# Reordering ScalarE, VectorE and GpSimd work in the mixer of a fused layer

**Trace summary.** One profiled execution on the slowest core, in us unless ns is written; L12 is line 12 of the kernel. 1 busy time (PEld: TensorE's weight loads), 2 busy tenths in 40 slices (PEclk: granted clock), 3 DMA queues, 4 the chain that ended last, 5 costly groups with the idle time before them and its releaser, 6 DMA issues.

```text
span 1105.3 us, 15494 instructions
## 1 busy us (share of the span) xinstructions
PE 1039.5 (94%) x5074; PEld 856.1 (77%) x5074; DVE 721.7 (65%) x1402; ACT 483.1 (44%) x849; POOL 657.9 (60%) x615
## 2 busy tenths in 40 slices
PE   5799999987898999999999999999999999999995
PEld 4677877865777888878888888888888778888884
DVE  6777777768855554786466556855566585666645
ACT  4577777665733333542233345422334432334320
POOL 6443543525957776763877766739776535876500
PEclk9899999989899999999999999999999999999998
DMA  5110111212312334753533349454335734334733
GB/s 191 40 38 22 58 57 38 77 39 67 105 58 96 112 106 154 251 175 126 169 108 114 115 151 327 151 173 132 114 115 188 250 124 134 115 115 141 259 101 118
DMA packets 68038, 138.83 MB, mean 126 GB/s; under 512 B 7680, under 2 KB 14080, under 8 KB 67840
## 3 DMA queue, kind: packets, MB, share of 16 engines
q1 hardware_dynamic: 67968, 137.95, 37.1%
HBM read 99.12 MB, written 38.80 MB: 125 GB/s over the span
## 4 chain that ended last, share of the span: by engine, by line
PE 48%; DVE 4%; POOL 2%; DMA 2%; ACT 1%; issue 1%; SPq 0%; DVEq 0%; ACTq 0%
PE bank L833 29%; PE bank L907 6%; PE bank L908 6%; PE bank L909 6%; DVE a_lo L1563 1%; DMA dn_raw<-in_w_dn 1%; POOL slot_lo L1832 1%; POOL hf_lo L1857 1%; DMA out<-res 1%; DVE xf L1532 0%; DMA slot_raw<-in_w_gu 0%; PE bank L825 0%; DVE x L1543 0%; ACT hf_hi L1146 0%; DVE res L1627 0%
## 5 line engine op out<-in xcount | busy, mean ns | idle before, releaser
L1832 POOL TENSOR_TENSOR slot_lo<-slot_raw,slot_hi 128x448 fp32r<-128x448 f32 x196 | 223.8, 1174 | 110.8 <-ACT slot_hi L1115 110.7
L833 PE MATMUL bank<-hf_hi,slot_hi 128*128 128x512 f32 x700 | 275.1, 393 | 5.3 <-issue 4.9
L833 PE MATMUL bank<-hf_hi,slot_lo 128*128 128x512 f32 x700 | 273.2, 390 | 0.0
L833 PE MATMUL bank<-hf_lo,slot_hi 128*128 128x512 f32 x700 | 273.2, 390 | 0.0
L907 PE MATMUL bank<-dn_hi,a_hi 128*128 128x512 f32 x400 | 157.9, 395 | 4.8 <-DVE a_lo L1563 4.8
L833 PEld LDWEIGHTS bank<-hf_hi,slot_hi 128*128 128x128 f32 x700 | 131.8, 188 | 36.5 <-issue 6.2
L1563 DVE TENSOR_TENSOR a_lo<-araw,a_hi 128x512 fp32r<-128x512 f32 x100 | 106.9, 1080 | 79.7 <-ACT a_hi L1157 79.6
L908 PE MATMUL bank<-dn_lo,a_hi 128*128 128x512 f32 x400 | 156.4, 391 | 0.0
L909 PE MATMUL bank<-dn_hi,a_lo 128*128 128x512 f32 x400 | 156.2, 391 | 0.0
L833 PEld LDWEIGHTS bank<-hf_hi,slot_lo 128*128 128x128 f32 x700 | 131.8, 188 | 27.8
L833 PEld LDWEIGHTS bank<-hf_lo,slot_hi 128*128 128x128 f32 x700 | 131.7, 188 | 27.4 <-issue 0.5
(11 more groups left out here) (161 smaller groups left out, 1928.5 us busy)
## 6 DMA issues: line engine op xcount, KB each, us to landing
act_scratch<-prod SPq DMA_DIRECT2D x50, 512.0 KB, 2.9
araw<-act_scratch SPq DMA_DIRECT2D x100, 256.0 KB, 3.3
slot_raw<-in_w_gu SPq DMA_DIRECT2D x50, 384.0 KB, 3.9
dn_raw<-in_w_dn SPq DMA_DIRECT2D x50, 256.0 KB, 5.2
a<-in_w_gu SPq DMA_DIRECT2D x50, 128.0 KB, 3.3
xin<-in_x SPq DMA_DIRECT2D x16, 256.0 KB, 2.7
xres<-in_x SPq DMA_DIRECT2D x16, 256.0 KB, 2.6
h_scratch<-h1b SPq DMA_DIRECT2D x16, 256.0 KB, 3.0
```

The source lines that it names most:

```text
L833: mm = nc.tensor.matmul(psum[:], w[slot][:, wb, k, :], h[:, xb, k, :], start=start and k == 0 and i == 0, stop=k == 1 and i == 2, skip_gro ...
L1832: G.tensor_tensor(lo[:, part], w[:, part], hi[:, part].bitcast(F32), ALU.subtract).then_inc(wt_lo, 1)
```

**Old kernel.**

| what | value |
| --- | --- |
| median of three runs | 1108.57 us (1108.39 to 1109.72) |
| profiled execution: its own time, its span | 1107.01 us, 1105.3 us |
| TensorE matmul busy over the span | 1039.5 us (94%) |
| VectorE, ScalarE, GpSimd busy | 721.7, 483.1, 657.9 us |
| TensorE busy, granted clock, 20 to 40 us | 12.54 us, 0.94 |
| TensorE busy, granted clock, 60 to 80 us | 20.00 us, 1.00 |
| TensorE busy, granted clock, 220 to 240 us | 16.28 us, 0.83 |
| TensorE busy, granted clock, 260 to 280 us | 14.46 us, 0.83 |

**Computes.**

```python
zxbcdt = x @ w_in.T                       # 2048 x 1284
z, xs, Bs, Cs, dt = split(zxbcdt)
xBC = silu(conv4(concat(xs, Bs, Cs)) + conv_b)
dt = softplus(dt + dt_bias);  a = dt * -exp(A_log)
cs = cumsum(a, within a chunk of 128)
att = (C B^T) * tril(exp(cs_q - cs_k))    # per head, 4 heads
Yd = att @ (x * dt)
states, prev = scan over chunks with exp(cs)
Y = Yd + C prev exp(cs) + D * x
h = res + (Y * silu(z)) @ w_out.T
# then: h + mlp(rmsnorm(h)), layernorm(x + h), layernorm(x + ffn(x))
```

**Modification.** In the projection ScalarE evacuates columns ahead of the silus that it used to do between them, and copies the decays of chunk 1 (`late`) in front of the first silu and no longer behind the square sums. In tile 0's second part all evacuations come in front of all silus. ScalarE also rounds the z columns of the input weights and the output weights, which GpSimd did. VectorE computes `y_lo` of chunk 0 behind the taps of columns 4 and 5, and in the other slot adds the residual in front of the remaining softplus steps and of one normalization. GpSimd makes its decay products in front of a low part in tile 6, where one low part of weights moves too.

```diff
@@ ScalarE: projection
                     evacuate(i, 2)
+                    evacuate(i, 3)
+                    late()
                     conv_silu(i, 0)
-                    evacuate(i, 3)
                     conv_silu(i, 1)
+                elif i.first == 0 and i.j is None:
+                    for m in range(PART0, MT):
+                        evacuate(i, m)
+                    for m in range(2, CONV_G):
+                        conv_silu(i, m)
                 else:
...
                     meanwhile()
+                    evacuate(i, 7)
                     conv_silu(i, 2)
-                    evacuate(i, 7)
+                    evacuate(i, 8)
                     conv_silu(i, 3)
-                    evacuate(i, 8)
                     evacuate(i, 9)
@@ ScalarE: mixer_slot
                 def late():
+                    if c == 0:
+                        decay_inputs(i, 1, parity(i))
+                        return
                     if here == NT1 - 2:
                         high_of_pair(0, 2)
                     decay_inputs(i.next(), 0, 1 - parity(i))
-                    if here == NT1 - 2:
-                        high_of_weights(0)
...
-                if c < CPT - 1:
-                    decay_inputs(i, c + 1, parity(i))
                 load_exp_table(i.of(CPT, c + 1))
...
                         square_h1(i, 0)
+                        high_of_weights(0)
                         high_of_sums(0, 1)
@@ ScalarE: start
+            for k in range(KT):
+                act.wait_ge(raw_z_k[k], 16)
+                nc.scalar.activation(win_hi[:, k, 0:COL_XBC], raw_in[:, k, 0:COL_XBC],
+                                     ACT.Copy).then_inc(wz_hi_ready, 1)
+
+            def out_weights():
+                sum_squares(Tile(1))
+                act.wait_ge(raw_out_in, 16)
+                for h in range(H):
+                    nc.scalar.activation(wout_hi[:, h, :], raw_out[:, h, :], ACT.Copy).then_inc(wout_hi_ready, 1)
+
-            projection(Tile(0), 0, lambda: sum_squares(Tile(1)))
+            projection(Tile(0), 0, late=out_weights)
@@ VectorE: mixer_slot, chunk 0
                     softplus_start(i.next())
+                    if here == NT1 - 2:
+                        normalize_pair(0, 1)
...
                     conv_pair(i.next(), 0, soft.step)
-                    if here == NT1 - 2:
-                        normalize_pair(0, 1)
                     conv_pair(i.next(), 2, small_steps)
+                    if not start:
+                        add_residual(prev, pc)
                     soft.rest()
                     if root is not None:
                         root.rest()
                         normalize_pair(0, 0)
-                    if not start:
-                        add_residual(prev, pc)
@@ VectorE: mixer_slot, chunk 1
-                    y_low(prev, pc)
...
                     conv_pair(i.next(), PART0, root_steps if ahead else lambda: None)
+                    y_low(prev, pc)
@@ GpSimd: mixer_slot
-                if low is not None:
-                    low_of_sums(0, low)
                 if c < CPT - 1:
                     decay_inputs(i, c + 1, b)
                 else:
                     decay_inputs(i.next(), 0, 1 - b)
+                if low is not None:
+                    low_of_sums(0, low)
@@ GpSimd: start and tile 6
-                G.tensor_tensor(win_hi[:, k, z_cols], raw_in[:, k, z_cols], one[:].to_broadcast([P, COL_XBC]),
-                                ALU.mult).then_inc(wz_hi_ready, 1)
...
-                G.tensor_tensor(wout_hi[:, h, :], raw_out[:, h, :], one[:].to_broadcast([P, DM]),
-                                ALU.mult).then_inc(wout_hi_ready, 1)
...
             third_sum(0, 1)
+            low_of_weights(0)
             mixer_slot(Tile(NT1 - 2), 1, (NT1 - 2) % 2, low=1)
             third_sum(0, 2)
-            low_of_weights(0)
```

**Estimate beforehand.** TensorE was taken to bound the mixer, the first 345 us, with its waits to be won. Gains 2 + 2.4 + 6 + 4 = 14.4 us less 3 for `y_lo`, net about 11: 1098 us, range 1090 to 1105.

**Outcome.** Change in run time: +1.6%.

The changed kernel took 1127.3 us (median of four runs, 1125.75 to 1127.55) against 1108.48 us before: a ratio of 1.0165, 95% interval 1.0149 to 1.0181. It is slower by about 19 us. The profiled execution has a span of 1125.6 us, with 1045.0 us of TensorE matmul, 733.2 of VectorE, 489.2 of ScalarE and 645.9 of GpSimd.

What follows compares the result with a forecast made beforehand.

Steps and rivals of the forecast that it cites:

- let `y_lo` cost 3 us in all: Mixer, seven tiles: output projection may wait up to 1 us each for `y_lo` behind six taps of 0.48 us; 3 us lost.
- The strongest other way: Mixer, seven tiles: `y_lo` 2 to 3 us behind TensorE's arrival costs up to 20 us against 14.4; 1114 us; no own chance.
- The chance of 0.05 for a slower kernel: Whole kernel: slower 0.05, within 0.2% 0.07, faster by over 0.2% 0.88.
- The gain of 14.4 us from everything else: Mixer: TensorE's shorter waits win 2 us in loop tiles, 2.4 in tile 0, 6 in tiles 5 and 6, 4 at the start.
- The start: Start of the mixer: waits of 4.8 and 2.6 us go, ScalarE's rounding and VectorE's taps give part back; 4 us remain.
- the two waits behind ScalarE's silus: Start of the mixer: TensorE's waits of 4.8 and 2.6 us were both to go.
- ScalarE's earlier copies of the decays: Loop tiles' second chunks: copies some 4 us earlier, but VectorE's residual addition limits the gain to 0.5 us each, four 2 us.
- Tile 0 was to win 2.4 us: Mixer, tile 0: no residual yet, so it wins its whole wait for the decay copies, 2.4 us.
- Tiles 5 and 6 were to win 6 us: Mixer: earlier residual addition shrinks its 4.9 us of waits together with the late decay copies; 6 us, some of it granted clock.
- The moves on GpSimd at the end of the mixer: End of the mixer: the handful of moves on GpSimd was taken as nothing.
- a microsecond in the mixer comes through to the end of the kernel: Behind the mixer: units and sweeps run at TensorE's pace, so a microsecond won comes through nearly whole.

**Why the prediction was wrong.**

The main cause: VectorE's `y_lo`, the low part of the mixer output that TensorE's output projection needs, was put behind the six taps (multiply-adds) of the last two convolution columns. There the taps run at the same time as GpSimd's products and are stretched by them, and TensorE waited for `y_lo` in the second chunk of seven of the eight tiles. Those waits add up to 19.7 us in the changed kernel. With `y_lo` alone moved, the kernel took 1127.5 us, the time of the whole change (1127.3); with `y_lo` alone put back it took 1099.96 us, against 1107.41 before.

- **The prediction let `y_lo` cost 3 us in all, up to 1 us in each of seven tiles. This step failed, and it decided the sign.** Measured, the move cost 1127.5 - 1107.41 = 20 us by itself. The prediction priced the six taps at 0.48 us each, read from a stretch in which GpSimd rests, and left out ten small steps of the norm's inverse square root that stand between them. At their new place they run while GpSimd does four products of 1.0 to 1.3 us, and then a tap takes 1.3 to 1.5 us and a small step on 128x2, otherwise 0.15, about 1.0. So `y_lo` started 7.40 us behind the start of the first tap, where the same taps and steps took 4.76 before, and TensorE waited 1.97 to 2.00 us in each of the four loop tiles. With three of the four products cut to 8 of 128 columns it was 4.77 us, the loop's waits vanished and the kernel took 1103.39 us; the same cut without the move of `y_lo` left the time at 1108.02. Two engines that will run at the same time have to be priced with rows in which they do.
- The Trainium skill, "SBUF — State Buffer", section "Who interferes with whom", says that a VectorE instruction with two SBUF inputs contends with a GpSimd instruction that reads SBUF, and that the port pair they share is an exclusive lock. The traces agree: a scalar_tensor_tensor on 128x2 took 0.96 us and ended 0.02 us behind GpSimd's product, against 0.16 us elsewhere. No run here shows the port itself.
- **The clock was left out of the loss.** Behind a wait of 2.30 us TensorE's products went from 0.40 to 0.63 us, the granted clock at its lower level (1.2 of 2.4 GHz) for a time, and the output projection took 4.40 us in place of 2.79. With `y_lo` alone moved this came in all four loop tiles, and each lost 4.1 us. In the changed kernel two loop tiles paid it (4.41 us each) and two did not (2.84 and 2.85), with the same wait of 2 us. From 140 to 160 us, which holds one that paid, the granted clock was 0.91 there and 1.00 before.
- **The strongest other way was named: `y_lo` 2 to 3 us late in each of seven tiles, 1114 us.** The wait and its size were right (19.7 us); why `y_lo` would be late was not said, and GpSimd is not in it. The time was too low, since it set the loss of up to 20 us against a gain of 14.4 and left the clock out. The chance of 0.05 for a slower kernel was small for a term that rested on no row in which VectorE and GpSimd work at once.
- **The gain of 14.4 us from everything else was sized too high.** With `y_lo` put back it was 1107.41 - 1099.96 = 7.5 us; the places that follow come from the two profiled executions, whose spans differ by 8.8. The start came out near its 4 us, but not by the path forecast, so this was partly luck. The first chunk's token product (line 703 of the kernel) came 3.75 us earlier. Of the two waits behind ScalarE's silus that were to go, 4.8 and 2.6 us, the first went and the second grew to 4.2, and a new one of 2.35 us came for a silu. In a loop tile ScalarE's earlier copies of the decays gave 0.4 us (0.5 forecast), because VectorE's residual addition is the next wait, as forecast; it grew from none to 1.2 us per loop tile. Tile 0 was to win 2.4 us and lost 0.8 instead: the first chunk's token product stood 3.75 us ahead and the next tile's only 2.96, with a new wait of 1.39 us for ScalarE to evacuate a bank. Tiles 5 and 6 were to win 6 us and won 3.8: the output projection stood 4.68 us ahead at the end of the loop and 8.49 at the end of the mixer. In tile 6 the waits of 1.33 us for `y_lo` in the first chunk and 0.73 for `hf_lo`, a low part that VectorE makes for the networks behind the mixer, grew to 4.15 and 3.90.
- **The moves on GpSimd at the end of the mixer were taken as nothing, without a reason.** One of them put a low part of 3.1 us behind the decay products of tile 6's second chunk. There the six taps took 7.14 us with `y_lo` put back and 4.51 in the kernel before, and the `hf_lo` for which TensorE then waits 3.90 us stands behind them on VectorE. This is read from the traces; no run moved the low part alone.
- That a microsecond in the mixer comes through to the end of the kernel held: in the changed kernel the last output projection of the mixer stood 18.94 us behind the one before, and the two profiled spans differ by 20.3 us.

**What to carry to other kernels.**

When an operation is moved behind others on its engine, list what the other engines do in that time and take the durations from a stretch where both are busy; the idle time that the move fills may be the time in which a neighbour works. Here the same taps and steps took 4.76 us behind GpSimd's products and 7.40 beside them. Idle time in front of an operation that releases the bottleneck is not free to fill: first ask whether what fills it will still end in time. Where a change holds several moves, the ones with a small gain each can be outdone by one of them, so price the move that stands nearest to the bottleneck first and with its worst row.

**What was not expected of the hardware.**

A VectorE operation that has to wait for GpSimd is recorded as long, not as late: a small step of the norm on 128x2 stands with 1.01 us of busy time, against 0.15 elsewhere. So with `y_lo` alone moved VectorE's busy time rose from 721.7 to 741.7 us with the same 1402 instructions, and the list of waits names none of it. And waits as short as 2.0 to 2.3 us were followed by the lower clock in some places and not in others, which made the loss of a loop tile 4.1 us where only `y_lo` was moved (waits of 2.30 us) and by turns 1.8 and 3.4 us in the whole change (waits of 1.97 to 2.00 us).
